# A vision tower with a tree layer and a routed expert layer: one program for both stages, buffers in dead tiles, a later set-up, and unread products on TensorE

## The chip, the core and the metric

The kernel runs on one core of a Trainium2 chip. The metric is device time in microseconds (us) of one execution; the median of the runs is compared. All data are float32, apart from a few 0/1 matrices and split biases in bfloat16.

## What is computed

2304 tokens (64 images of 36 patches, width 256) pass through five layers, each with a layer norm ahead of it:

```python
h = tokens(x)                      # layer norm, 768 -> 256, layer norm, position table
h = h + attn0(norm(h))             # 16 heads of 64, softmax, mixing of the heads, norm over the heads
h = h + tree(norm(h))              # 2048 tree nodes, silu, only the nodes on the path count, -> 256
h = h + attn1(norm(h))             # 16 heads of 16; the softmax rows are summed and scale v
h = h + experts(norm(h)) + shared(norm(h))   # 16 experts, the two best of each token; shared 704 wide
```

`experts` is `silu(x w1 + b1) * (x w3 + b3)`, times `w2`, plus `b2`, weighted by the token's two softmax scores.

## The kernel before

**Stage one (`phase1`)** takes the tokens in 8 blocks of 288 (8 images, three tiles of 96 rows). Each of the five engines has an order written out by hand (`PE_ORDER`, `ACT_ORDER`, `DVE_ORDER`, `POOL_ORDER`, `SP_ORDER`). A name is one step; `name>` is done one block ahead and `name<` one block behind, `name<<` two behind, so that a round holds the start of block r+1, the attention and tree of block r, and the second attention and shared layer of block r-1. Ahead of round 0 only the `>` steps of block 0 run; behind round 7 follow two rounds with what is left of the last blocks. Steps that the text speaks of:

- `patch`, `patchM`, `turnp0..2`, `embed0..1`, `turne`, `ln2`, `ln3`, `ln4`, `xA`, `qk0..7`: patches normed (VectorE), turned and multiplied (TensorE L800, L753), turned back (L760), normed twice on VectorE, turned again (L767), queries and keys (L822).
- `S0..3`, `T0..3`, `M0..3`, `Va/Vb`, `W0..3`: scores of a pair of images (L851), their transposes (L861), the mixing of heads (L871), values (L836), attention times values (L880).
- `leafP`, `leafT`, `leafX`, `q1a..c`, `s1_0..3`, `r1_0..3`, `o1P`, `o1T`, `o1X`: end of the tree layer and the second attention. `q1c` (v of the second attention, L753) waits for VectorE's first four steps of `s1_0`; the `s1` scores are L940, the `r1` products L951; `leafX` and `o1X` turn the normed rows (L767).
- `sh`, `up`, `lg`, `rk`, `shP`, `shT`, `shN`: shared layer, gates, ranks, the block's rows into `out`. `rk` scatters slot entries into DRAM (POOL L586). `count`, `place`, `list` build, in the last round, the table `tilei` that names each tile's expert and first slot.

Before any of it VectorE clears tiles and all eight PSUM banks, splits the expert biases into three bfloat16 parts (`parts`), waits until they lie in DRAM, folds the gain into `w_tok` and prepares small operands: 33 steps, each waiting for the one before. TensorE and ScalarE wait for all (`made`, `SETUP`).

**Stage two (`phase2`)** is a second block of programs with buffers of its own. 51 tiles of 128 sorted token slots: SP loads a tile's slot list (`Queue.load`, L185), POOL gathers its rows (L191), TensorE turns them (L1513), multiplies by the expert's `w1` and `w3` with the bias as a three-row product (L1518, L1520), turns the result (L1532) and multiplies by `w2` (L1542); POOL adds the scaled rows to `out` (L1479). The expert weights `we` come in by three prefetches in the last rounds of stage one, over tiles that are then dead. The first slot lists are asked for by step `slots`, two blocks behind, so after `shN` of the last block; the slot lists, the gathers ahead and the program of each engine follow that order.

Of the kernel before, what the change touches and what calls it, by code (L numbers as in the profile page):

```python
# [22 lines left out]
F32 = mybir.dt.float32  # L23
BF16 = mybir.dt.bfloat16
# [11 lines left out]
NB = B // IB  # L36
# [33 lines left out]
SPLIT = 12 + 5  # L70
SETUP = 28 + 5
LOOKED_UP = 2 * NT + 7
RT_STEPS = LOOKED_UP + 7
PLACED = 10


def layout(parts):

    at, out = 0, {}
    for name, width in parts:  # L80
# [7 lines left out]
                   ("pos", NT * D), ("minushalf", L), ("start", 1), ("token", 2 * NT)])  # L88


def constants():
# [20 lines left out]
    put("start", 128 * r[:, None])  # L112
    put("token", np.tile(r[:, None] + TT * np.arange(NT) - TB, (1, 2)))
# [22 lines left out]
def program(nc, dram, out_dram):  # L136
    ctx = ExitStack()
    with ctx:
# [25 lines left out]
        phase2(nc, dram, out_dram, bank, we, we_in, C, queue, bias_parts, semaphore)  # L164
# [42 lines left out]
def phase1(nc, dram, out_dram, bank, we, we_in, load, const, C, queue, bias_parts, semaphore):  # L207
    slots, token_x = queue.slots, queue.token_x
    ctx = ExitStack()
    with ctx:  # L210
# [15 lines left out]
        def columns(parts, start, n):  # L226
# [94 lines left out]
        place = big[0:TILES, 3, 0:2]  # L321
        soft = sb("soft", [128, H * L])
# [18 lines left out]
        small_in = semaphore("small_in")  # L341
        qkv_in = semaphore("qkv_in")
# [96 lines left out]
        first = [(w_tok[:, :, :], dram["w_tok"]), (const[:, :], dram["const"])]  # L439
        small = [  # L440
            (g_ln1[:, :], dram["g_ln1"]), (wx[:, :], dram["wx"]), (toward32, dram["toward"]),
# [29 lines left out]
        SP_ORDER = """load> prefetch< prefetch_more< sh0< prefetch_rest< slots<< shN<"""  # L471
# [15 lines left out]

        block = ctx.enter_context(nc.Block())

        @block.sync  # L490
        def _(sp):
# [4 lines left out]
            def steps(s, r):  # L496
# [47 lines left out]
            rounds(sp, SP_ORDER, steps)  # L544
            sp.wait_ge(spilled_h.sem, spilled_h.at(NB, 0))
# [4 lines left out]
        def _(pool):  # L550
# [8 lines left out]

            pool.wait_ge(first_in, 16 * len(first))  # L560
# [38 lines left out]
            rounds(pool, POOL_ORDER, steps)  # L599

        @block.scalar
        def _(act):
            def copy(dst, src, sem, **kw):
                nc.scalar.activation(dst, src, ACT.Identity, **kw).then_inc(sem.sem, 1)  # L604

            act.dma_start(b32, dram["b_e"]).then_inc(b_in, 16)
# [1084 lines left out]
```

## Time and profile before

| | |
|---|---|
| median of three runs | 1613.42 us (1611.09 to 1614.23) |
| the profiled execution: its own time, its span | 1613.75 us, 1611.9 us |
| TensorE matmuls busy | 1417.4 us, 88% of the span |
| VectorE, ScalarE, GpSimd busy | 753.6, 590.0, 438.7 us |
| mean granted TensorE clock | 0.927 (1.00 is 2.4 GHz) |
| first matmul | at 26.17 us |
| stage one's last matmul ends, stage two's first begins | 1317.2 us, 1334.9 us |

A time in the trace counts from the span's start. The granted clock is 1.00 at 2.4 GHz and 0.50 at 1.2 GHz; a window that holds both lies between. A float32 matmul shows as two records.

### The profile page before, as it was taken

The numbers are of one execution on the slowest core, as the hardware profiler recorded it, in microseconds if no ns is written. First come the engines' busy times: TensorE is split into PE (matmuls) and PEld (weight loads), VectorE is DVE, ScalarE is ACT, GpSimd is POOL, SyncE is SP. The second block draws the span as 40 slices with busy tenths as digits, with TensorE's granted clock in tenths as the row PEclk, the third lists the DMA queues.
The fourth block names the chain that finished last, engine by engine and source line by source line (L and its number), as shares of the span: only waits on it lengthen the run. The fifth ranks groups of instructions, "written<-read, shape, count | busy, mean of one in ns | idle before, by whom it ended". The sixth has DMA issues, their size and how long they took to land. (4 is left out here: it accounts for less than half of the span.)

```text
span 1611.9 us, 28292 instructions
## 1 busy us (share of the span) xinstructions
PE 1417.4 (88%) x10823; PEld 1003.4 (62%) x10823; DVE 753.6 (47%) x2030; ACT 590.0 (37%) x1269; POOL 438.7 (27%) x314
## 2 busy tenths in 40 slices
PE   2677898999899899989998998999597568999996
PEld 2545666767676776667676766766465445666664
DVE  4253364675567456555736664673443431222221
ACT  1231533462354246334614533462232212333332
POOL 0061241042214113320602332041101023455553
PEclk9788898999899999989999998999688678999999
DMA  7300000000001000000000010000009022333332
GB/s 263 122 5 18 1 23 1 9 8 23 2 9 30 1 9 8 23 2 9 9 23 9 2 30 1 9 8 1 8 25 371 8 73 35 53 54 51 53 52 35
DMA packets 30467, 59.57 MB, mean 37 GB/s; under 512 B 12890, under 2 KB 24298, under 8 KB 26959
## 3 DMA queue, kind: packets, MB, share of 16 engines
q1 hardware_dynamic: 17209, 44.01, 8.2%
q0 software_dynamic: 11328, 13.42, 5.0%
q8 instruction: 90, 1.47, 0.4%
q10 hardware_dynamic: 1798, 0.32, 0.1%
q14 instruction: 42, 0.34, 0.1%
HBM read 46.22 MB, written 12.11 MB: 36 GB/s over the span
## 5 line engine op out<-in xcount | busy, mean ns | idle before, releaser
L604 ACT ACTIVATE we<-bank 128x288 f32<-128x288 f32 (+3 forms) x400 | 182.4, 499 | 257.0 <-PE bank L822 93.9
L753 PE MATMUL bank<-xTB,we 128*128 128x288 f32 x704 | 215.1, 443 | 28.2 <-DVE big L1229 24.3
L580 POOL TENSOR_TENSOR var<-var,const 100x36 f32<-100x36 f32 x32 | 199.8, 6245 | 58.7 <-DVE we L1184 58.1
L753 PEld LDWEIGHTS bank<-xTB,we 128*128 128x128 f32 x704 | 135.2, 205 | 78.0 <-DVE big L1229 25.4
L1520 PE MATMUL bank<-we,xgT 128*128 x408 | 150.0, 491 | 0.0
L822 PE MATMUL bank<-we 128*128 128x288 f32 x512 | 136.8, 420 | 1.6 <-ACT we L604 1.6
L836 PE MATMUL bank<-we 128*101 128x512 f32 x256 | 124.2, 614 | 1.9 <-ACT we L604 1.7
L753 PE MATMUL bank<-big,we 128*128 128x288 f32 x512 | 125.5, 406 | 0.0
L1479 POOL DMA_INDIRECT out<-yx,slot x51 | 80.9, 1587 | 131.6 <-ACT yx L1601 108.2
L753 PE MATMUL bank<-we 128*128 128x288 f32 x448 | 114.7, 415 | 0.6 <-ACT we L604 0.6
L822 PEld LDWEIGHTS bank<-we 128*128 128x128 f32 x512 | 97.5, 196 | 27.8 <-ACT we L604 2.2
L753 PE MATMUL bank<-xTB,w_sh 128*128 128x288 f32 (+1 forms) x384 | 112.2, 436 | 3.0 <-ACT xTB L604 1.6
L753 PEld LDWEIGHTS bank<-big,we 128*128 128x128 f32 x512 | 96.7, 190 | 28.4 <-issue 2.3
L1619 DVE SCALAR_TENSOR_TENSOR ax<-ax,bank 128x352 f32<-128x352 f32 x51 | 26.6, 522 | 162.7 <-ACT ax L1589 162.7
L753 PEld LDWEIGHTS bank<-we 128*128 128x128 f32 x448 | 85.9, 195 | 23.7 <-issue 0.7
L1209 DVE SCALAR_TENSOR_TENSOR big<-bank,const,zb 128x288 f32<-128x288 f32 x128 | 66.2, 517 | 69.9 <-PE bank L788 63.4
L555 POOL TENSOR_SCALAR rsB<-mvB 96x3 f32<-96x3 f32 x16 | 4.5, 280 | 339.5 <-DVE mvB L1072 339.5
L1520 PEld LDWEIGHTS bank<-we,xgT 128*128 128x128 f32 x408 | 70.1, 191 | 38.8 <-issue 17.6
L604 ACT ACTIVATE zb<-bank,b_tree 128x288 f32<-128x288 f32 x128 | 63.0, 493 | 71.1 <-DVE big L1209 38.1
L753 PEld LDWEIGHTS bank<-xTB,w_sh 128*128 128x128 f32 (+1 forms) x384 | 68.6, 192 | 28.1 <-DVE big L1269 3.7
L575 POOL TENSOR_SCALAR var<-var 100x36 f32<-100x36 f32 x32 | 8.5, 265 | 274.0 <-DVE var L1176 274.0
L555 POOL TENSOR_SCALAR rsA<-mvA 96x3 f32<-96x3 f32 x24 | 4.7, 194 | 286.3 <-DVE mvA L1072 167.6
(170 smaller groups left out, 2239.2 us busy)
## 6 DMA issues: line engine op xcount, KB each, us to landing
we<-in_we SPq DMA_DIRECT2D x1, 11968.0 KB
we<-in_patches SPq DMA_DIRECT2D x8, 864.0 KB, 5.6
we<-in_we SPq DMA_DIRECT2D x1, 3264.0 KB
we<-in_w_qkv SPq DMA_DIRECT2D x1, 3072.0 KB
token_x<-xg SPq DMA_DIRECT2D x8, 288.0 KB, 2.6
out<-big SPq DMA_DIRECT2D x8, 288.0 KB, 2.6
we<-in_we SPq DMA_DIRECT2D x1, 2176.0 KB
we<-in_w_tree SPq DMA_DIRECT2D x1, 2048.0 KB, 15.7
```

Source lines behind the costliest of these rows:

```text
L555: nc.gpsimd.tensor_scalar(mid, var_ap, 1.0, eps, ALU.mult, ALU.add).then_inc(done.sem, 1)
L575: nc.gpsimd.tensor_scalar(var[:, 1, :], var[:, 0, :], 1.0 / H, 1e-3, ALU.mult, ALU.add).then_inc(mix_rstd.sem, 1)
L580: nc.gpsimd.tensor_tensor(var[:, 2, :], var[:, 1, :], minus[0:SP2, 0:L], ALU.pow).then_inc(mix_rstd.sem, 1)
L604: nc.scalar.activation(dst, src, ACT.Identity, **kw).then_inc(sem.sem, 1)
L753: last = nc.tensor.matmul(dst, weight[0:n, k, cols], x[0:n, k, :], start=k == 0, stop=k == chunks - 1)
L822: last = nc.tensor.matmul(bank[c % 2][:, 0:TB], w_qkv[:, k, c * 128:(c + 1) * 128], images[:, k, :, 0:L], start=k == 0, stop=k == DC - 1)
L836: last = nc.tensor.matmul(bank[n][0:VR, :], xTA[:, k, 2 * SLOT * p:2 * SLOT * p + VR], w_qkv[:, k, 2 * INNER + 512 * n:2 * INNER + 512 * ( ...
L1209: v.scalar_tensor_tensor(big[:, e, :], bank[7][:, 0:TB], C("right")[:, e % 2:e % 2 + 1], zb[:, e % 2, :], ALU.is_equal, ALU.mult).then_inc ...
L1479: nc.gpsimd.indirect_dma_start(out=out_dram, out_offset=bass.IndirectOffsetOnAxis(ap=slot[:, x.s, 0:1].bitcast(I32), axis=0), in_=yx[:, x. ...
L1520: last = nc.tensor.matmul(dst, xgT[:, x.k, m, :], weight(e, 128, a + m * INTER, INTER), start=False, stop=m == DC - 1)
L1619: v.scalar_tensor_tensor(ax[:, x.k, 0:INTER], ax[:, x.k, 0:INTER], 1.0, z1_bank[x.b], ALU.add, ALU.mult).then_inc(silu_done, 1)
```

## The change

Three things change together.

1. **One program.** `phase2` becomes `experts`, which returns a function per engine; each engine runs its own directly behind its stage-one steps. The tiles' buffers lie in tiles of stage one that are dead by then (`big`, `w_out1`); the rings of `ax` and `yx` have two places, not three. The clears ahead of stage two go away but for `ax`'s last column, now in `list`. The bias product is of 48 rows: `parts48` holds all experts' parts, and `which`, made in `list` by one more small matmul and one comparison, has ones in the three rows of a tile's expert. `parts48` is loaded ahead of the last weight prefetch. `slots` comes one round earlier, ahead of `shN`, and loads three lists instead of six. POOL waits until the last rows of stage one are in `out` before it goes on.
2. **Set-up.** VectorE clears only the banks, then takes block 0's patch statistics; `scale()` follows them, and `setup()` comes behind the norm of block 0's patches. GpSimd clears `xTA` and `prob`; `sc` is not cleared. The constants are loaded ahead of `w_tok`. SP stores the split biases behind all weights. TensorE waits for the banks at `turnp0`, for the scaled weights at `embed`, for the whole set-up at `xA`.
3. **Unread products.** `idle_products(b, n)` issues n matmuls of the identity with 256 columns of constants into a bank that nobody reads, at the head of the steps named in `chains` and `opening`, ahead of the step's own waits.

The order of the other steps stays.

```diff
-SPLIT = 12 + 5
-SETUP = 28 + 5
+BANKS = 8
+SCALED = BANKS + 7
+SPLIT = SCALED + 5
+SETUP = SPLIT + 10
+CLEARED = 2
 LOOKED_UP = 2 * NT + 7
 RT_STEPS = LOOKED_UP + 7
-PLACED = 10
+PLACED = 12
...
+    put("third", r[:, None] // 3)
...
+        early = big[:, 0:8, :].rearrange("p a t -> p (a t)")
+        late = big[:, 11:14, :].rearrange("p a t -> p (a t)")
+        axT = early[:, 0:3 * IC * 128].rearrange("p (k c t) -> p k c t", k=3, c=IC)
+        xgT = early[:, 1152:1152 + 3 * DC * 128].rearrange("p (k c t) -> p k c t", k=3, c=DC)
+        parts48 = early[0:3 * E_, 1920:1920 + INTER].bitcast(BF16)
+        which = early[0:3 * E_, 1920 + INTER:1920 + INTER + 26].bitcast(BF16)[:, 0:TILES]
+        ax = late[:, 0:2 * (INTER + 1)].rearrange("p (k n) -> p k n", k=2)
+        yx = w_out1
...
-        first = [(w_tok[:, :, :], dram["w_tok"]), (const[:, :], dram["const"])]
+        first = [(const[:, :], dram["const"]), (w_tok[:, :, :], dram["w_tok"])]
...
-        SP_ORDER = """load> prefetch< prefetch_more< sh0< prefetch_rest< slots<< shN<"""
+        SP_ORDER = """load> prefetch< prefetch_more< sh0< prefetch_rest< slots< shN<"""
...
+        tiles = experts(nc, out_dram, bank, we, we_in, parts48, which, xgT, ax, axT, yx, ident, queue, semaphore)
...
+                    sp.dma_start(parts48, bias_parts.rearrange("e (k n) -> (e k) n", k=3)).then_inc(we_in, 16)
...
-                    for t in range(XG):
+                    for t in range(AHEAD):
...
-                        sp.wait_ge(made, SPLIT)
-                        sp.dma_start(bias_parts, parts.rearrange("e k n -> e (k n)")).then_inc(parts_out, 16)
                         sp.wait_ge(small_in, 16 * len(small))
                         sp.dma_start(w_qkv[:, :, :], dram["w_qkv"]).then_inc(qkv_in, 16)
                         sp.dma_start(att[:, :, :, :].rearrange("q g m i -> q (g m i)"), dram["att_sums"]).then_inc(qkv_in, 16)
                         for dst, src in rest:
                             sp.dma_start(dst, src).then_inc(rest_in, 16)
+                        sp.wait_ge(made, SPLIT)
+                        sp.dma_start(bias_parts, parts.rearrange("e k n -> e (k n)")).then_inc(parts_out, 16)
...
+            tiles.sync(sp)
...
+            nc.gpsimd.memset(xTA[:, :, :], 0.0).then_inc(cleared, 1)
+            nc.gpsimd.memset(prob[:, :, :], 0.0).then_inc(cleared, 1)
...
+            pool.wait_ge(spilled_h.sem, spilled_h.at(NB, 0))
+            tiles.gpsimd(pool)
...
-            act.wait_ge(made, SETUP)
...
+            tiles.scalar(act)
...
+            def idle_products(b, n):
+
+
+                for _ in range(n):
+                    nc.tensor.matmul(bank[b][:, 0:256], ident, const[:, 0:256], start=True, stop=True)
+
+            chains = {"xA": (0, 1, 18), "leafX": (NB - 1, NB - 1, 9), "o1X": (NB - 2, NB - 1, 9), "s1_0": (0, NB - 1, 4),
+                      "q1c": (0, NB - 1, 5), "r1_1": (NB - 2, NB - 1, 3), "r1_2": (NB - 2, NB - 1, 4), "r1_3": (NB - 2, NB - 1, 3)}
+            opening = {"S1": 2, "S2": 2, "T1": 2, "T2": 2, "M1": 2, "T3": 5, "M2": 2, "W0": 2, "W1": 3, "W2": 2, "W3": 4}
...
-            pe.wait_ge(made, SETUP)
...
+                if s in chains and chains[s][0] <= r <= chains[s][1]:
+                    idle_products(2, chains[s][2])
+                if s in opening and r == 0:
+                    idle_products(6, opening[s])
...
+                        if r == 0:
+                            pe.wait_ge(made, BANKS)
...
+                    if r == 0:
+                        pe.wait_ge(made, SETUP)
+                        pe.wait_ge(cleared, CLEARED)
...
+                    nc.tensor.matmul(bank[0][0:3 * E_, 128:128 + TILES], place[:, 0:1].to_broadcast([TILES, 3 * E_]), ident[0:TILES, 0:TILES],
+                                     start=True, stop=True)
...
+            pe.wait_ge(placed, PLACED)
+            tiles.tensor(pe, lambda: pe.wait_ge(hB_ready.sem, hB_ready.at(NB - 1, 3 * NT)))
...
-            step(v.memset(load[:, :], 0.0))
-            step(v.memset(sc[:, :, :], 0.0))
-            step(v.memset(prob[:, :, :], 0.0))
-            step(v.memset(xTA[:, :, :], 0.0))
...
+            def scale():
+
+                dve.wait_ge(gain_in, 16)
+                dve.wait_ge(first_in, 16 * len(first))
+                for k in range(KP):
+                    step(v.tensor_scalar(w_tok[:, k, :], w_tok[:, k, :], g_ln1[:, k:k + 1], None, ALU.mult))
+                step(v.memset(load[:, :], 0.0))
+                assert n[0] == SCALED
...
+            def setup():
+
+                dve.wait_ge(b_in, 16)
+                for k in range(3):
+                    step(v.tensor_copy(parts[:, k, :], b32))
+                    if k < 2:
+                        step(v.tensor_tensor(b32, b32, parts[:, k, :], ALU.subtract))
+                assert n[0] == SPLIT
+                dve.wait_ge(small_in, 16 * len(small))
+                step(v.tensor_reduce(wm[:, 0:1], wx[:, :], X, ALU.add, negate=True))
...
                         v.bn_aggr(mvA[:, j, :], stA[:, j, :]).then_inc(patch_stats.sem, 1)
+                    if r == 0:
+                        scale()
...
                         norm(patch[:, j, :], patch[:, j, :], mvA, rsA, j, patch_norm)
+                    if r == 0:
+                        setup()
...
+                    put(v.tensor_scalar(which, bank[0][0:3 * E_, 128:128 + TILES], C("third", 3 * E_), None, ALU.is_equal))
+                    put(v.memset(ax[:, :, INTER:INTER + 1], 2.0))
...
-            sp.dma_start(bias[:, :, :], bias_parts.rearrange("e (k n) -> k e n", k=3)).then_inc(bias_in, 16)
-            for t in range(XG, TILES):
...
-            v.memset(ones3[:, :], 1.0).then_inc(made, 1)
-            v.memset(ax[:, :, INTER:INTER + 1], 2.0).then_inc(made, 1)
-            v.memset(axT[:, :, :, :], 0.0).then_inc(made, 1)
-            v.memset(a_bank[:, :], 0.0).then_inc(made, 1)
...
+def experts(nc, out_dram, bank, we, we_in, parts48, which, xgT, ax, axT, yx, ident, queue, semaphore):
+    RING = 3
...
+    def sync(sp):
+        for t in range(AHEAD, TILES):
+            if t >= SLOT_RING:
+
+                sp.wait_ge(y_added, (t - SLOT_RING + 1) * 16)
+            queue.load(sp, t)
+        sp.wait_ge(y_added, 16 * TILES)
...
+    def tensor(pe, last_rows_read):
+
+        pe.wait_ge(we_in, 16 * 4)
...
+            nc.tensor.matmul(dst, which[:, x.t:x.t + 1].to_broadcast([3 * E_, 128]), parts48[:, b:b + INTER], start=True, stop=False)
...
+            if not x.has(1):
+                last_rows_read()
...
+            if x.has(2):
+                act.wait_ge(a_turned, x.t - 1)
+            nc.scalar.activation(ax[:, x.b, 0:INTER], z1_bank[x.b], ACT.Tanh, scale=0.5).then_inc(tanh_done, 1)
...
+            if x.has(2):
+                act.wait_ge(y_added, (x.t - 1) * 16)
+            nc.scalar.activation(yx[:, x.b, :], y_bank[x.b], ACT.Copy, scale=slot[:, x.s, 1:2]).then_inc(y_ready, 1)
```

Left out are the copies of the other functions of `phase2` into `experts`, which only change `x.k` into `x.b` where a ring has two places, and the remaining set-up steps, which move as they are.

## Rows read from the trace of the kernel before

**Rows 1.** The granted clock in 40 equal slices of the span, in tenths.

```profile
PEclk9788898999899999989999998999688678999999
```

**Rows 2.** Windows: length, busy PE PEld DVE ACT POOL (x), PEclk, DMA share, GB/s.

```profile
414.00:429.00 15.00, 10.68 (x217) 8.52 (x218) 10.92 (x31) 3.52 (x9) 8.48 (x11) 0.66 0.02 3
...
1238.50:1239.00 0.50, 0.00 (x0) 0.00 (x0) 0.48 (x2) 0.00 (x0) 0.00 (x0) 0.76 0.87 279
...
1236.00:1299.00 63.00, 39.07 (x368) 28.86 (x367) 24.96 (x87) 13.86 (x29) 7.74 (x10) 0.62 0.17 61
```

**Rows 3.** Waits of TensorE in the whole span: us in total, times, longest.

```profile
PE bank L940 <- issue: 25.1, 12, 3.1
PE bank L753 <- DVE big L1229: 24.3, 8, 4.4
...
PE bank L767 <- DVE xg L1075: 15.9, 3, 5.3
```

**Rows 4.** Waits of TensorE in rounds 1 to 6 alone (255 to 1010 us).

```profile
PE bank L753 <- DVE big L1229: 23.1, 6, 4.4
```

**Rows 5.** Timeline of the start: start us, us, engine, what [idle before <-releaser].

```profile
1.86 0.43 SPq L523 DMA_DIRECT2D const<-in_const  x1
...
3.63 0.48 DVE L1037 MEMSET bank<- 128x512 f32 x1 [0.18 <-DVE we L1035]
...
14.28 2.29 DVE L1049 TENSOR_SCALAR we<-we,g_ln 128x256 f32<-128x256 f32 x6 [2.03 <-DMA bias_parts<-big]
...
19.27 2.85 DVE L1101 BATCH_NORM_STATS2 stA<-we 96x6 f32<-96x384 f32 x6
...
24.17 1.85 DVE L1075 TENSOR_SCALAR we<-we,mvA,rsA 96x768 f32<-96x768 f32 x3 [1.55 <-POOL rsA L558]
...
26.17 1.19 PE L800 MATMUL bank<-const,we 96*128 96x96 f32 x6 [26.17 <-DVE we L1075]
```

**Rows 6.** DMA issues of the start: KB each, median us to landing.

```profile
const<-in_const SPq DMA_DIRECT2D x1, 640.5 KB, 9.1
```

**Rows 7.** Timeline of block 0 behind its norm.

```profile
49.77 1.22 PE L767 MATMUL bank<-const,we 96*128 96x96 f32 x6 [9.98 <-DVE we L1075]
...
56.03 0.41 ACT L604 ACTIVATE we<-bank 128x288 f32<-128x288 f32 x1 [1.51 <-PE bank L822]
...
60.85 0.41 ACT L604 ACTIVATE we<-bank 128x288 f32<-128x288 f32 x1 [0.56 <-PE bank L822]
```

**Rows 8.** Timeline of round 0, TensorE.

```profile
82.59 3.11 PE L836 MATMUL bank<-we 128*101 128x512 f32 x4
...
90.69 0.65 PE L861 MATMUL bank<-const,we 100*128 100x100 f32 x5 [3.09 <-ACT we L604]
```

**Rows 9.** Timeline of round 2, TensorE.

```profile
408.94 2.10 PE L753 MATMUL bank<-xTB,we 128*128 128x288 f32 x8
...
414.18 1.75 PE L940 MATMUL bank<-big 64*36 64x36 f32 x127 [2.48 <-issue]
...
420.35 4.21 PE L753 MATMUL bank<-xTB,we 128*128 128x288 f32 x8 [2.59 <-DVE big L1229]
```

**Rows 10.** Timeline between the stages.

```profile
1309.26 1.06 POOL L586 DMA_INDIRECT slots<-entry,spot  x1 [0.30 <-issue]
...
1316.37 0.86 PE L760 MATMUL bank<-const,soft 128*96 128x128 f32 x6 [0.59 <-ACT soft L604]
...
1319.98 6.38 SPq L185 DMA_DIRECT2D slot<-slots  x6
1322.54 1.01 POOL L191 DMA_INDIRECT xg<-token_x,slot  x1 [12.21 <-issue]
...
1334.91 0.66 PE L1513 MATMUL bank<-const,xg 128*128 128x128 f32 x2 [17.68 <-DMA bias<-bias_parts]
```

**Rows 11.** All 51 gathers, L191, issue to landing.

```profile
DMA to landing us min/median/max: 2.6/2.8/3.8
```

**Rows 12.** The bias product of stage two, L1518: ns min/median/max.

```profile
L1518 PEldq FUSED_REGOPS  x102: 46/46/46, 1336.0 to 1592.6; - x102
```

More of the change, by code:

```diff
@@ L87 @@
                    ("head4", 4), ("right", 2), ("below", TT), ("below16", E_), ("iota", E_),
-                   ("pos", NT * D), ("minushalf", L), ("start", 1), ("token", 2 * NT)])
+                   ("pos", NT * D), ("minushalf", L), ("start", 1), ("third", 1), ("token", 2 * NT)])
 def constants():
@@ L341, in phase1 @@
         small_in = semaphore("small_in")
+        gain_in = semaphore("gain_in")
+        cleared = semaphore("cleared")
         qkv_in = semaphore("qkv_in")
@@ L632, in steps @@
                 if s == "xA":
+                    if r == 0:
+                        act.wait_ge(made, SETUP)
                     act.wait_ge(xA_turned.sem, xA_turned.at(r, 1))
@@ L1030, in step @@
                 dve.wait_ge(made, n[0])
-            step(v.memset(load[:, :], 0.0))
-            step(v.memset(sc[:, :, :], 0.0))
-            step(v.memset(prob[:, :, :], 0.0))
-            step(v.memset(xTA[:, :, :], 0.0))
             for i in range(8):
                 step(v.memset(bank[i][:, :], 0.0))
-            dve.wait_ge(b_in, 16)
-            for k in range(3):
-                step(v.tensor_copy(parts[:, k, :], b32))
-                if k < 2:
-                    step(v.tensor_tensor(b32, b32, parts[:, k, :], ALU.subtract))
@@ L1043, in _ @@
-            assert n[0] == SPLIT
-            dve.wait_ge(parts_out, 16)
-            dve.wait_ge(small_in, 16 * len(small))
-            dve.wait_ge(first_in, 16 * len(first))
-            for k in range(KP):
-                step(v.tensor_scalar(w_tok[:, k, :], w_tok[:, k, :], g_ln1[:, k:k + 1], None, ALU.mult))
-            step(v.tensor_reduce(wm[:, 0:1], wx[:, :], X, ALU.add, negate=True))
-            step(v.tensor_scalar(wm[:, 1:2], wm[:, 0:1], 1.0 / H, None, ALU.mult))
-            step(v.tensor_scalar(wx[:, :], wx[:, :], wm[:, 1:2], None, ALU.add))
@@ L1054, in _ @@
-            step(v.tensor_tensor(mix8[:, :, :], wx[:, :].unsqueeze(1).to_broadcast([128, IG, H]),
-                                 C("query").unsqueeze(2).to_broadcast([128, IG, H]), ALU.mult))
-            step(v.tensor_scalar(b_tree2[:, :], b_tree[:, :], 0.5, None, ALU.mult))
-            step(v.tensor_scalar(b_sh12[:, :], b_sh1[:, :], 0.5, None, ALU.mult))
-            for c in range(DC):
-                step(v.tensor_scalar(b_k1[:, c, :], C("head4"), b_in1[:, 2 + c:3 + c], None, ALU.mult))
@@ new lines, in setup @@
+            def setup():
[7 more added lines that the diff above has]
+                step(v.tensor_reduce(wm[:, 0:1], wx[:, :], X, ALU.add, negate=True))
+                step(v.tensor_scalar(wm[:, 1:2], wm[:, 0:1], 1.0 / H, None, ALU.mult))
+                step(v.tensor_scalar(wx[:, :], wx[:, :], wm[:, 1:2], None, ALU.add))
+                step(v.tensor_tensor(mix8[:, :, :], wx[:, :].unsqueeze(1).to_broadcast([128, IG, H]),
+                                     C("query").unsqueeze(2).to_broadcast([128, IG, H]), ALU.mult))
+                step(v.tensor_scalar(b_tree2[:, :], b_tree[:, :], 0.5, None, ALU.mult))
+                step(v.tensor_scalar(b_sh12[:, :], b_sh1[:, :], 0.5, None, ALU.mult))
+                for c in range(DC):
+                    step(v.tensor_scalar(b_k1[:, c, :], C("head4"), b_in1[:, 2 + c:3 + c], None, ALU.mult))
+                step(v.tensor_scalar(b_q1[:, :], b_in1[:, 0:2], 0.25, None, ALU.mult))
+                step(v.tensor_copy(toward[:, :], toward32))
+                v.tensor_copy(token[:, :, :], C("token", TT).rearrange("p (e j) -> p e j", e=2)).then_inc(made, 1)
+                dve.wait_ge(made, SETUP + 1)
+                assert n[0] == SETUP, n[0]
@@ L1192, in steps @@
                     e = int(s[1:])
+                    if r == 0 and e == 0:
+                        dve.wait_ge(parts_out, 16)
                     if e % 2 == 0:
```

346 lines of the change are left out of this document (154 added, 192 removed).

## The prediction

> **What bounds the kernel now.** I read the granted clock in 40 slices first: it is below full in more than half of them, in every round and above all at 1130 to 1300 us [rows 1]. The reader is to see a repeated dip, not a slow kernel. Windows of 3 us around each dip then showed what stands there: TensorE waits, the clock falls to 0.50, and the work behind the wait runs at half rate for some microseconds. One such window holds 10.68 us of matmuls in 15 us at a mean clock of 0.66; the last one holds 39.07 us in 63 us at 0.62 [rows 2]. The list of TensorE's waits says which step each belongs to: `s1_0` (L940), `q1c` (VectorE's `big`, L1229), `o1X`, `r1` [rows 3, 4]. In between TensorE is busy all the time, so in rounds 0 to 6 it sets the pace; in the two last rounds and at both ends a chain over all engines does. The timelines of the start and of the stage boundary give the two longest waits, 26.17 us and 17.68 us [rows 5, 10].
>
> What half rate costs is read from the same code at both clocks. Eight records of a projection take 4.21 us after the wait in round 2 and 2.10 us before it [rows 9]. ScalarE's copies of `qk` follow each other every 1.51 + 0.41 = 1.92 us at the low clock and every 0.56 + 0.41 = 0.97 us at the high one; each is two products of 288 columns [rows 7]. An unread product of 256 columns is thus 0.97/2 x 256/288 = 0.43 us, or 0.85 us at the low clock.
>
> **The start.** VectorE's chain up to the first matmul has the clears, the splitting of the biases, a wait of 2.03 us for their store, scaling 2.29, small set-up, statistics 2.85, norm 1.85 [rows 5]. In the new order the eight bank clears end at 0.81 + 8 x 0.66 = 6.1 us, statistics from about 7.1 (the patches were issued first) to 10.4. `scale()` needs the constants and `w_tok`: both were in by 1.86 + 9.1 = 11.0 us, and their swap leaves the sum of bytes as it is [rows 5, 6]. Scaling and the small clear end at 13.4; GpSimd's root, free from 11.0, is ready by 12.3; the norm ends at 15.3. First matmul at 15.4 instead of 26.17, **10.7 us**. The set-up moved behind the norm (3.4 us of splitting, 2.7 of small steps) ends at 21.5, while TensorE is in `turnp` and `embed` until 28; `ln2`, queued behind it on VectorE, is not delayed. Without that cover it would cost its 6 us. `xA` comes at 39 us, and `w_qkv`, issued as before when the small loads are in, is there. GpSimd's two clears run before the constants land. The stored biases come behind all weights on SP, which nobody needs before the tree layer of block 0.
>
> **Block 0 and 1, `xA`.** Before each TensorE waits 9.98 us (the second 9.56) [rows 7]. 18 products fill 7.7 us of it. If the clock holds, the turn takes 0.66 instead of 1.22 and the first `qk` chunks lose nothing: 3.8 us for block 0, 2.2 for block 1.
>
> **Round 0.** 28 products, 12.0 us, stand ahead of 11 steps. Most gaps hold them: `T3` had 3.09 us for 2.1 [rows 8]. Behind `S2`, `M3` and `Va3` there is none or half, so `T1`, `M1`, `W1`, `W3` come 0.4 to 1.3 us later, 3.4 in all. Against it about 10 us of half-rate loss go away (a row of it: 3.11 us for four `Va` records that take 1.9 at the full clock). On the chain I find **6 us**.
>
> **Rounds 1 to 6.** 4 products (1.7 us) in the 2.48 us before `s1_0`; 5 (2.1) ahead of `q1c`, where the six waits sum to 23.1 us, 2.6 to 4.4 each [rows 4, 9]. They fit; nothing is queued later. `q1c` then falls from 4.21 to 2.1, the turn behind it from 1.17 to 0.66, `s1_2` by 0.3: 2.4 us a round, as TensorE is on the path behind it, **14 us**.
>
> **The last two rounds.** There q1c's wait is only (24.3 - 23.1)/2 = 0.6 us [rows 3, 4], so the 5 products make it 0.6 to 1.1 us late, and give 2.0 back. `s1_2` 0.6, two `r1` (1.1 us at the low clock) 0.5 each, `o1P` with its copies 2.0, the turn at `o1X` 0.6 (5.3 us of wait for 3.8 of products), shared layer and gates 2 + 1: 8.6 us, and 10.9 in the last, with `leafX` and `q1a` [rows 2, 3]. Together **19.5**.
>
> **The boundary.** Before, the lists are issued at 1319.98, behind `shN`; POOL gathers at 1322.54, 2.56 later; the barrier and the bias load then hold TensorE to 1334.91. Now SP needs the table (about 1310.6) and the scatters, the last issued at 1309.26 + 1.06 and landing, like a gather, 2.8 later: about 1313 [rows 10, 11]. List and gather, 2.56 + 2.8, put block rows at 1318, when TensorE ends at 1317.2. So 17 us less, less nothing for the weights (their load ran until about 1309). POOL then waits for `shN`'s rows, some 1321.2, and gathers tile 3 at 1322.5, needed only at 1332. The first tile also ran at the low clock: 2.4. **19.4 us.** Rings of two cost nothing: `ax` is free as soon as TensorE turns it; an add is issued and landed 4.5 us after its `yx`, a tile takes 5.1.
>
> **The sum.** 10.7 + 6.0 + 6 + 14 + 19.5 + 19.4 = 75.6 us if the clock holds everywhere. It may not: 2.3 us stay idle ahead of `xA` and of some `q1c`, 1.4 ahead of `o1X`, and at 1238.8 us it fell 1.4 us after the last product. I take off 1 for `xA`, 1 for round 0, 2 in rounds 1 to 6, 2.5 in the last two: 69 us. Span 1611.9 - 69 = 1542.9; the execution lies 1.85 above its span (1613.75), and the median 0.33 below it: **1544 us**.
>
> Below the full clock the mean is 0.927, so (1 - 0.927)/0.5 x 1611.9 = 235 us of the span are at half clock. The Trainium skill ("TensorE: Matmul & The Clock Gate", section Terms) prices throttled time at itself times one minus the ratio, an estimate of 118 us. This trace does not bear that out as time to be won: most of it is idle waiting, and my steps find 45 to 50.
>
> **The rivals.**
> - *The clock still falls in the gaps that stay* (0.21). For it: the fall after 1.4 us, and `s1` scores of 64x36 that kept no clock. Against: the fill leaves over half of each gap busy. Then `xA` gives 3 instead of 5, rounds 1 to 6 8 instead of 12, the last two 12 instead of 17: 1555.
> - *The boundary keeps a wait* (0.09): scatters that land later, or a gather behind them. Each us late is a us; 8 gives 1552.
> - *Stage two gets a shorter tile* (0.08): the bias product's address is no longer computed, 46 ns x 102 = 4.7 us [rows 12]: 1539. Its sign may turn if 48 rows with a broadcast load slower; by the same row 5 us either way is the bound, 0 my value.
> - *The start doesn't move* (0.03), as the loads are the bound: 1555.
> - *Slower* (0.02): the products run at the low clock. Then they overrun: `xA` 15.4 for 9.98, `q1c` 4.3 for 0.6, and so on through the list, 54 us in all against 27.7 that start and boundary give: 1640. It decides once more than half of that overrun is real. Against: `embed`, dense products too, raises the clock in the start.
> - *All half-clock time comes back* (0.01), by the windows' mean clock: 235 x 0.5 + 28 = 146 us, 1468. The rule cited above would have it so.
>
> **The numbers.** The forecast's own case has 0.56, its range 1535 to 1553. For 8 in 10 I take 1530 to 1562, which holds the first four cases and the start. Faster by over 0.2% (what this measurement can tell, some 3 us) 0.97, the same 0.01, slower 0.02.
>
> **What would show it.** First matmul near 15.4; mean clock of 0.97 or more, with 1.00 behind each `q1c`, and those eight records at 2.1 us; no window at 0.50 in 1060 to 1240; TensorE idle under 2 us between the stages; a tile of 5.1 us as before. A `q1c` at 4.2, a first `xA` behind 15 us of products, or a first turn of stage two more than 3 us after stage one's last matmul would prove it wrong.

## The result and the profile after

The median is 1570.89 us (four runs, 1567.79 to 1577.77) against 1613.16 us for the kernel before on the same chip (1611.09 to 1614.23): a ratio of 0.9745, with a 95% interval of 0.973 to 0.976. The forecast was 1544 us with a range of 1530 to 1562. The direction was right; the gain was 42 us and not 69, and the time lies outside the range.

The profiled execution has a span of 1571.6 us and a mean granted clock of 0.976 (0.927 before). The clock of its page, in 40 slices, against [rows 1]:

```profile
PEclk9799999999999999999999999999999989999999
```

The dips of rounds 1 to 7 have gone from the slices. What is left is in the start and at the end of stage one. The list of TensorE's waits over the whole span (us in total, times, longest), against [rows 3, 4]:

```profile
PE bank L838 <- DVE we L1125: 17.1, 2, 15.9
PE bank L865 <- DMA we<-in_att_sums: 12.6, 1, 12.6
PE bank L786 <- DVE big L1285: 12.2, 6, 2.1
PE bank L983 <- issue: 9.7, 11, 1.4
...
PE bank L800 <- DVE xg L1125: 4.2, 3, 1.4
...
PE bank L1556 <- DMA xg<-token_x,slot: 3.4, 1, 3.4
```

`q1c` (L786 behind L1285) now waits 12.2 us in six times, not 23.1; `s1_0` (L983) and `o1X` (L800 behind `xg`) have shrunk in the same way. One row is new and, apart from the 15.9 us ahead of the first matmul of all, the longest: the first `qk` product waits 12.6 us for a load, `att_sums`.

**Where the 40.3 us of the span came from.** Five points of TensorE's timeline can be found in both traces. The third and fourth columns are their times, the fifth is what the stretch that ends there gave, the last is what the prediction had for that stretch after its deductions for the clock (of the 1 us for `xA`, 0.6 is taken off in the first row and 0.4 in the second).

| stretch | its end | before | after | gained | predicted |
|---|---|---|---|---|---|
| start, block 0 | first score `S0` | 71.10 | 69.34 | 1.8 | 13.9 |
| round 0, block 1's `xA` | `S0` of round 1 | 171.63 | 168.16 | 1.7 | 6.8 |
| rounds 1 to 6 | `S0` of round 7 | 1030.24 | 1015.43 | 11.3 | 12 |
| last rounds | stage one's last turn | 1316.37 | 1290.20 | 11.4 | 17 |
| boundary | first turn of stage two | 1334.91 | 1294.50 | 14.2 | 19.4 |

The last column sums to 69.1, the measured one to 40.4. Stage two itself changed nothing: the first turns of its tiles come 5.11 us apart in both traces (1402.91 and 1408.02 after, 1402.25 and 1407.36 before). So four of five terms were clearly too large, and the first alone holds 12 of the 29 us. The timeline of the start, against [rows 5, 7], start us, us, engine, what, [idle before <- releaser]:

```profile
14.55 0.35 SPq L542 DMA_DIRECT2D we<-in_att_sums  x1
14.94 0.38 SPq L544 DMA_DIRECT2D we<-in_w_out  x1
15.37 13.79 SPq L544 DMA_DIRECT2D we<-in_w_tree  x1
...
15.92 3.68 PE L838 MATMUL bank<-const,we 96*128 96x96 f32 x18 [15.92 <-DVE we L1125]
...
37.40 0.69 PE L800 MATMUL bank<-const,we 96*128 96x96 f32 x6 [1.95 <-DVE we L1125]
50.69 11.52 PE L865 MATMUL bank<-we 128*128 128x288 f32 x37 [12.61 <-DMA we<-in_att_sums]
```

The first matmul comes at 15.92 (15.4 was forecast), block 0's turn at `xA` 12.4 us earlier than before and at the full clock. Then everything stands until 50.69, only 1.1 us before the 51.79 of the kernel before. The gain of the start was made and lost again inside 14 us.

The timeline of the boundary, against [rows 10]:

```profile
1282.50 0.92 POOL L604 DMA_INDIRECT slots<-entry,spot  x1 [0.30 <-issue]
...
1288.66 2.67 SPq L188 DMA_DIRECT2D slot<-slots  x3
1290.20 0.86 PE L793 MATMUL bank<-const,soft 128*96 128x128 f32 x6 [0.59 <-ACT soft L624]
...
1291.30 1.00 POOL L194 DMA_INDIRECT xg<-token_x,slot  x1 [7.87 <-issue]
...
1294.50 0.66 PE L1556 MATMUL bank<-const,xg 128*128 128x128 f32 x2 [3.44 <-DMA xg<-token_x,slot]
```

The wait of 17.68 us is now 3.44. The lists are issued 5.2 us after the end of the last scatter's issue (1282.50 + 0.92 to 1288.66), not 2.8. The list of SP's waits and the list of its instructions split this:

```profile
SPq L527 <- DMA slots<-entry,spot: 12.1, 1, 12.1
...
L187 SPq TENSOR_LOAD <-tilei x51: 262/268/468, 1287.7 to 1507.4; - x51
```

SP needs the table, which VectorE had done by 1284.3, and the scatters; its wait ends with the scatters, and at 1287.7 it reads the table's first entry into a register, so 4.3 us after the end of the last issue. From there to the list's issue it takes another 1.0 us. List and gather then take 5.8 us (1288.66 to 1294.50).

### The profile page after: what moved, and what is told of

Same layout as the page of the kernel before. It is cut to its first block and busy times, and to the rows that moved or that the text cites. A ratio compares the mean times of both kernels' runs of the same rounds, so it can differ in the third digit from the quotient of the medians.

```text
span 1571.6 us, 28915 instructions
## 1 busy us (share of the span) xinstructions
PE 1460.1 (93%) x11191; PEld 1043.3 (66%) x11191; DVE 749.6 (48%) x2025; ACT 589.7 (38%) x1269; POOL 439.7 (28%) x316
## 5 line engine op out<-in xcount | busy, mean ns | idle before, releaser
L786 PE MATMUL bank<-xTB,we 128*128 128x288 f32 x704 | 204.1, 426 | 16.0 <-DVE big L1285 12.2
L598 POOL TENSOR_TENSOR var<-var,const 100x36 f32<-100x36 f32 x32 | 199.9, 6246 | 58.7 <-DVE we L1238 58.1
L786 PEld LDWEIGHTS bank<-xTB,we 128*128 128x128 f32 x704 | 129.3, 196 | 64.2 <-DVE big L1285 14.6
L1563 PE MATMUL bank<-we,big 128*128 x408 | 150.3, 491 | 0.0
L865 PE MATMUL bank<-we 128*128 128x288 f32 x512 | 136.4, 419 | 13.4 <-DMA we<-in_att_sums 12.6
L786 PE MATMUL bank<-big,we 128*128 128x288 f32 x512 | 125.5, 406 | 0.0
L879 PE MATMUL bank<-we 128*101 128x512 f32 x256 | 120.0, 597 | 0.3 <-ACT we L624 0.2
L1525 POOL DMA_INDIRECT out<-w_out,slot x51 | 80.9, 1586 | 125.8 <-ACT w_out L1641 116.1
L786 PEld LDWEIGHTS bank<-big,we 128*128 128x128 f32 x512 | 96.7, 190 | 28.4 <-issue 2.3
L786 PE MATMUL bank<-we 128*128 128x288 f32 x448 | 112.5, 409 | 0.6 <-ACT we L624 0.6
L786 PE MATMUL bank<-xTB,w_sh 128*128 128x288 f32 (+1 forms) x384 | 110.0, 430 | 3.0 <-ACT xTB L624 1.6
L1653 DVE SCALAR_TENSOR_TENSOR big<-big,bank 128x352 f32<-128x352 f32 x51 | 26.6, 522 | 162.6 <-ACT big L1629 162.6
L786 PEld LDWEIGHTS bank<-we 128*128 128x128 f32 x448 | 84.6, 192 | 22.9 <-issue 0.7
L1563 PEld LDWEIGHTS bank<-we,big 128*128 128x128 f32 x408 | 70.1, 191 | 38.8 <-issue 17.6
L768 PE MATMUL bank<-const 128*128 128x256 f32 x366 | 88.5, 388 | 0.0
L786 PEld LDWEIGHTS bank<-xTB,w_sh 128*128 128x128 f32 (+1 forms) x384 | 67.3, 189 | 27.1 <-DVE big L1325 3.5
## 6 DMA issues: line engine op xcount, KB each, us to landing
we<-in_w_tree SPq DMA_DIRECT2D x1, 2048.0 KB, 26.6
```

The lines of the kernel that those rows point to most:

```text
L598: nc.gpsimd.tensor_tensor(var[:, 2, :], var[:, 1, :], minus[0:SP2, 0:L], ALU.pow).then_inc(mix_rstd.sem, 1)
L768: nc.tensor.matmul(bank[b][:, 0:256], ident, const[:, 0:256], start=True, stop=True)
L786: last = nc.tensor.matmul(dst, weight[0:n, k, cols], x[0:n, k, :], start=k == 0, stop=k == chunks - 1)
L865: last = nc.tensor.matmul(bank[c % 2][:, 0:TB], w_qkv[:, k, c * 128:(c + 1) * 128], images[:, k, :, 0:L], start=k == 0, stop=k == DC - 1)
L879: last = nc.tensor.matmul(bank[n][0:VR, :], xTA[:, k, 2 * SLOT * p:2 * SLOT * p + VR], w_qkv[:, k, 2 * INNER + 512 * n:2 * INNER + 512 * ( ...
L1525: nc.gpsimd.indirect_dma_start(out=out_dram, out_offset=bass.IndirectOffsetOnAxis(ap=slot[:, x.s, 0:1].bitcast(I32), axis=0), in_=yx[:, x. ...
```

## The experiments

Eight kernels, in two groups; each group had runs of the kernel before beside it (median 1613.52 and 1613.0). Ratios are to that kernel, of four runs each, so they can be compared with each other and with the 0.9745 of the changed kernel.

| kernel | median us | ratio (95%) |
|---|---|---|
| e1, change without products | 1596.95 | 0.9895 (0.9879 to 0.9912) |
| e2, products alone | 1586.5 | 0.9832 (0.9805 to 0.9859) |
| e3, `att_sums` load in two parts | 1562.12 | 0.9675 (0.9658 to 0.9691) |
| e4, more products | 1563.78 | 0.9696 (0.968 to 0.9712) |
| e5, own semaphore for `att_sums` | 1562.58 | 0.9684 (0.9668 to 0.97) |
| e6, without the opening's products | 1582.94 | 0.9811 (0.9794 to 0.9827) |
| e7, two places for GpSimd's root | 1570.71 | 0.9739 (0.972 to 0.9757) |
| e8, e3 + e4 + e7 | 1551.63 | 0.9616 (0.96 to 0.9632) |

**e1, the change without the products.** The `if s in chains` and `if s in opening` lines go:

```diff
-                if s in chains and chains[s][0] <= r <= chains[s][1]:
-                    idle_products(2, chains[s][2])
-                if s in opening and r == 0:
-                    idle_products(6, opening[s])
```

> The changed kernel without any unread product; all else stays. Theory (losses by landmarks): program and set-up alone give 1.8 us up to the first scores and 14.2 at the stage boundary, the products gave 24, so the ratio to before is 0.990 (about 1597 us) and the mean clock near 0.93 again. Rival: the products only fill time that was free anyway and the gain is the boundary's and the start's; then the time stays at 0.975 to 0.98.

**e2, the kernel before with the products alone.** The same four lines, `idle_products`, `chains` and `opening` put into the kernel before.

> The kernel before with the unread products and nothing else of the change. Theory: they give what the landmarks show, 24.5 us, and some 3.8 more in block 0, where the kernel before isn't held by a transfer: 1585 us, ratio 0.983. Rival: they help only in the joined program; then 0.99 or more.

Measured: e1 gains 16.6 us, e2 27.0; together 43.6, against 42.3 for the whole change in its own comparison. The two parts hardly touch each other. Rounds 1 to 6 show that the clock is the products' doing alone: one window over them, of the kernel before, of e1, of e2 and of the changed kernel, one after the other (length, busy PE PEld DVE ACT POOL, granted clock, DMA share, GB/s):

```profile
255.00:1010.00 755.00, 710.08 (x6387) 520.66 (x6389) 440.96 (x1222) 323.50 (x692) 195.61 (x136) 0.96 0.04 11
```
```profile
255.00:1010.00 755.00, 710.21 (x6397) 520.77 (x6397) 440.91 (x1222) 323.46 (x691) 195.41 (x136) 0.96 0.04 11
```
```profile
255.00:1010.00 755.00, 732.88 (x6571) 539.24 (x6570) 446.84 (x1236) 326.56 (x697) 195.44 (x136) 0.99 0.05 11
```
```profile
255.00:1010.00 755.00, 733.17 (x6574) 539.07 (x6573) 447.61 (x1239) 326.76 (x697) 195.44 (x136) 0.99 0.04 11
```

Busy time of TensorE rises by 23 us, which is the 6 x 9 products, and the rounds get shorter all the same.

**e3, the load of `att_sums` in two parts.** `att_sums` has 101 rows of 4608 bytes. One transfer becomes two, of 96 and of 5 rows:

```diff
-                        sp.dma_start(att[:, :, :, :].rearrange("q g m i -> q (g m i)"), dram["att_sums"]).then_inc(qkv_in, 16)
+                        for q in (slice(0, 96), slice(96, VR)):
+                            sp.dma_start(att[q, :, :, :].rearrange("q g m i -> q (g m i)"), dram["att_sums"][q, :]).then_inc(qkv_in, 16)
...
-                            pe.wait_ge(qkv_in, 32)
+                            pe.wait_ge(qkv_in, 48)
```

> The changed kernel with the load of att_sums (101 rows) as two, of 96 and 5 rows. Theory: as one transfer it goes through one of the 16 DMA engines at 25 GB/s, lands at 50.6 us and holds the first qk; split, it lands before 38 us, the wait of 12.6 us goes, the first qk run at the full clock, and the time falls by 13 to 15 us to about 1556 (ratio 0.965). Rival: all 16 engines are full with weights until 50 us anyway, so the split load lands late too and the time stays within 3 us.

**e5, an own semaphore.** The load stays in one part, but `qk0` waits for `w_qkv` alone; `att_sums` is awaited where it is first read, in round 0:

```diff
-                        sp.dma_start(att[:, :, :, :].rearrange("q g m i -> q (g m i)"), dram["att_sums"]).then_inc(qkv_in, 16)
+                        sp.dma_start(att[:, :, :, :].rearrange("q g m i -> q (g m i)"), dram["att_sums"]).then_inc(sums_in, 16)
...
-                            pe.wait_ge(qkv_in, 32)
+                            pe.wait_ge(qkv_in, 16)
...
+                    if r == 0 and p == 0:
+                        pe.wait_ge(sums_in, 16)
...
+                    if r == 0 and p == 0:
+                        dve.wait_ge(sums_in, 16)
```

> The changed kernel; the load of att_sums stays one transfer, but has a semaphore of its own that is awaited where its rows are first used (the first scaling of the attention matrix and the first product with it), and the first qk wait for w_qkv alone. Theory: what cost 12.6 us was the wait for this one load, not the bandwidth; the first qk start near 39 us as in the split, S0 at 58, and the time is that of the split, 1560 to 1563. Rival: w_qkv itself was as late, and the time stays at 1570.

Both take the new wait away whole. The first `qk` and the first `S0` in e3's trace:

```profile
39.97 17.47 PE L866 MATMUL bank<-we 128*128 128x288 f32 x64 [0.87 <-ACT we L625]
58.03 0.78 PE L895 MATMUL bank<-we 64*36 64x36 f32 x64 [0.59 <-ACT we L625]
```

`S0` is at 58.03 in e3 and 57.59 in e5, after 69.34 in the changed kernel and 71.10 in the one before: 11.3 and 11.8 us come back there, so nearly all that the first term lacked. The ratios are better by 0.0070 and 0.0061, 11 and 10 us. e3's gain is thus less than the 13 to 15 us that I had expected of it.

Why the load is slow can be read from a few rows. They are the window 24 to 26 us of the kernel before, where hardly anything but this load seems to be under way, and the same window of e3 (columns as above), then SP's issue of `w_tree`, the second load behind it, in e3:

```profile
24.00:26.00 2.00, 0.00 (x0) 0.00 (x0) 1.83 (x3) 0.00 (x0) 0.06 (x1) 1.00 0.06 25
```
```profile
24.00:26.00 2.00, 2.00 (x10) 1.57 (x9) 0.00 (x0) 0.41 (x1) 0.00 (x0) 1.00 1.04 247
...
15.64 0.50 SPq L545 DMA_DIRECT2D we<-in_w_tree  x1
```

A share of 0.06 is one of the 16 DMA engines; it moves 25 GB/s, so that 454.5 KB take some 19 us even alone. SP's issue of `w_tree` took 13.79 us in the changed kernel and takes 0.50 in e3; in the kernel before it was the issue of `w_out`, right behind `att_sums`, that took 12.03. The Trainium skill ("DMA: Bandwidth & Descriptors", section Why a DMA increments its semaphore by 16 and not by 1) says that a transfer is spread over the largest number of engines up to 16 that divides its slowest dimension. 101 is a prime, 96 is not: by that rule one engine against 16. The share of 0.06 agrees; in e3's window other loads move too, so there the 16 can't be told apart.

Only this load has packets of 4608 bytes, one for each row. In the traces the 101 packets run from 23.1 to 49.8 us in the kernel before, from 23.1 to 49.7 in the changed one, from 23.7 to 50.3 in e5, and from 22.8 to 26.4 in e3. So the load came in no later than before the change. The changed kernel's wait ended 1 us after the last packet; in the kernel before TensorE reached `qk` only at 51.79, about 1 us later than that, and no row shows a wait.

**e7, a second place for GpSimd's root.** In round 0 a root of 6.13 us on GpSimd (L598) starts only when VectorE has read the one before; e7 gives `var` a fourth row:

```diff
-var = sb("var", [SP2, 3, L])
+var = sb("var", [SP2, 4, L])
...
-                    if p:
-                        pool.wait_ge(att_ready.sem, att_ready.at(r, 2 * p))
+                    if p >= 2:
+                        pool.wait_ge(att_ready.sem, att_ready.at(r, 2 * (p - 1)))
```

> The changed kernel with two places for GpSimd's root (var[:, 2 + p % 2]), so that root p waits for the scaling of pair p-2, not p-1. Theory of the pace of round 0: three roots come 1.4 us sooner each, round 0 and perhaps the round without an older block get 3 to 4 us shorter, 1567; rounds 1 to 6 stay, as TensorE has no gap there. Rival: the root isn't on the path of round 0: no change.

The second and third root, in the changed kernel and in e7:

```profile
91.40 6.12 POOL L598 TENSOR_TENSOR var<-var,const 100x36 f32<-100x36 f32 x1 [2.44 <-DVE we L1238]
99.98 6.12 POOL L598 TENSOR_TENSOR var<-var,const 100x36 f32<-100x36 f32 x1 [0.86 <-DVE we L1238]
```
```profile
89.44 6.12 POOL L598 TENSOR_TENSOR var<-var,const 100x36 f32<-100x36 f32 x1
97.32 6.60 POOL L598 TENSOR_TENSOR var<-var,const 100x36 f32<-100x36 f32 x1
```

In the kernel before and in the changed one alike, the four roots start within 27.3 and 27.0 us (84.09 to 111.42; 81.57 to 108.55). In e7 it is 23.6 (81.96 to 105.60), and `W2`, which waits for VectorE's step behind the root's (2.27 us in the changed kernel), comes at 107.97, not 109.86. `S0` of round 1 comes at 165.71, not 168.16. So round 0 was set by this chain at its end and not by TensorE at half rate, and 2.5 us of it can be had. The total stayed where it was and missed the 1567 expected (0.9739 and 0.9745, intervals that overlap): at round 7 0.5 us of the lead was left (`S0` at 1014.90). Most of it went at the head of round 1, where the granted clock of 168 to 182 us is 0.51 in e7 and 0.76 in the changed kernel; how the clock comes to differ follows.

**e4, more products.** Ahead of `q1c` 9 and not 5 (rounds 1 to 6), ahead of `leafX` and `o1X` 12 and not 9, ahead of `xA` 22 and not 18, and 7 new ones ahead of stage two's first tile:

```diff
-                    idle_products(2, chains[s][2])
+                    idle_products(2, 9 if s == "q1c" and r < NB - 2 else chains[s][2])
...
-            chains = {"xA": (0, 1, 18), "leafX": (NB - 1, NB - 1, 9), "o1X": (NB - 2, NB - 1, 9), "s1_0": (0, NB - 1, 4),
+            chains = {"xA": (0, 1, 22), "leafX": (NB - 1, NB - 1, 12), "o1X": (NB - 2, NB - 1, 12), "s1_0": (0, NB - 1, 4),
...
             pe.wait_ge(placed, PLACED)
+            idle_products(2, 7)
```

> The changed kernel with more unread products where the waits had room: 9 instead of 5 ahead of q1c in rounds 1 to 6, 12 instead of 9 at leafX and o1X, 22 instead of 18 at xA, 7 new ones between the stages. Theory (the clock fell in what stayed idle): rounds 1 to 6 give 4 us, the shared layers and gates of the last two blocks 5, the first tile 2: about 1560, ratio 0.968, and clock 0.985. Rival: the clock is at its floor from other causes (small matmuls between), or the products overrun the waits: no change or slower than the changed kernel.

It gains 7 us in its time (0.9696 against 0.9745, 8 us by the ratios), less than forecast. Why it gains shows in two rounds of the changed kernel that run the same code. `q1c` in rounds 2 and 3:

```profile
414.45 2.21 PE L786 MATMUL bank<-xTB,we 128*128 128x288 f32 x8 [2.05 <-DVE big L1285]
...
557.16 3.86 PE L786 MATMUL bank<-xTB,we 128*128 128x288 f32 x8 [2.06 <-DVE big L1285]
```

The same ten records of products stand ahead (L768), the wait is 2.05 and 2.06 us, and in one the eight records take 2.21 us and in the other 3.86. Behind the one the clock falls: the granted clock of 556 to 558 is 0.78 and of 558 to 560 is 0.50 (1.2 GHz), while 414 to 416 has 1.00. The round with the fall takes 144.4 us (`s1_0` at 550.99 and 695.35), the one without 142.7 (408.28 and 550.99). In the changed kernel this is so in three rounds of six, in e3 in two, in e5 and e7 in three, in e6 in four. A wait of about 2 us (1.6 to 2.4) was left ahead of `q1c` in all thirty, so 15 of 30 such waits let the clock fall. e4 leaves 0.3:

```profile
407.56 4.15 PE L768 MATMUL bank<-const 128*128 128x256 f32 x18
412.04 2.21 PE L786 MATMUL bank<-xTB,we 128*128 128x288 f32 x8 [0.33 <-DVE big L1286]
...
561.90 0.19 PE L983 MATMUL bank<-big 64*36 64x36 f32 x1 [0.27 <-issue]
562.55 0.19 PE L983 MATMUL bank<-big 64*36 64x36 f32 x1 [0.46 <-issue]
563.18 0.72 PE L983 MATMUL bank<-big 64*36 64x36 f32 x36 [0.44 <-issue]
```

There `q1c` takes 2.21 us in all six rounds, and the clock behind it stays at 1.00. Of rounds 2 to 6 (`S0` to `S0`) four take 142.6 to 142.8 us; the one from 438.91 to 583.42 takes 144.5 at the full clock behind `q1c`, with three gaps inside `s1` scores that the profile puts on nothing (the last three rows). What these gaps are is open.

The last rounds show the same, with one fall of another kind. The clock of 1126 to 1156, where `o1X` of the last block but one lies, in the changed kernel and in e4:

```profile
1126.00:1156.00 30.00, 24.74 (x230) 19.43 (x228) 15.79 (x57) 5.28 (x12) 1.08 (x2) 0.89 0.04 11
```
```profile
1126.00:1156.00 30.00, 25.07 (x244) 19.73 (x243) 16.32 (x61) 6.78 (x14) 1.08 (x2) 1.00 0.04 12
```

The wait ahead of that `o1X` was 1.38 us long in the changed kernel and is gone in e4. But shortly before this window e4 has a fall that the changed kernel doesn't have:

```profile
1118.00:1128.00 10.00, 7.66 (x31) 5.35 (x33) 3.05 (x8) 1.88 (x4) 0.45 (x1) 0.66 0.00 0
```

It stands around a gap of 1.70 us in the middle of the unread products ahead of `q1c`, which the profile puts on nothing. From 1110 to 1160 the mean clock is 0.93 in both kernels; past 1126 e4 has no fall until stage two is nearly done. And block 1's `xA`, which still waits 1.77 us and runs its first chunks at 0.71 in the changed kernel (152 to 156), has no wait and 1.00 in e4; `S0` of round 1 comes at 166.68, not 168.16. At the boundary the clock stays at full: the first turn of stage two takes 0.41 us and not 0.66, and from that turn to the end of the span it is 274.5 us (1286.63 to 1561.1) and not 277.1. The changed kernel's windows there, and e4's timeline:

```profile
1284.00:1286.00 2.00, 2.00 (x9) 1.24 (x7) 0.21 (x2) 0.00 (x0) 0.00 (x0) 1.00 0.01 0
...
1294.00:1296.00 2.00, 1.03 (x3) 0.39 (x3) 0.00 (x0) 0.38 (x1) 0.81 (x1) 0.60 0.73 196
1296.00:1298.00 2.00, 2.00 (x5) 1.17 (x4) 0.00 (x0) 0.00 (x0) 0.89 (x1) 0.50 0.15 30
```
```profile
1275.18 0.92 POOL L604 DMA_INDIRECT slots<-entry,spot  x1 [0.30 <-issue]
1281.12 2.65 SPq L188 DMA_DIRECT2D slot<-slots  x3
...
1286.63 0.41 PE L1557 MATMUL bank<-const,xg 128*128 128x128 f32 x2
```

**e6, without the opening's products.**

```diff
-                if s in opening and r == 0:
-                    idle_products(6, opening[s])
```

> The changed kernel without the 28 unread products of round 0. Theory (round 0 is paced by GpSimd's four roots in a row, 8.57 us from one to the next in both kernels, so a faster TensorE wins only at its start and end): 1.5 us slower, about 1572, hardly to be told from the changed kernel. Rival, my first reckoning: they are worth 6 us, so 1577.

This missed: 12 us slower than the changed kernel by the medians and 11 by the ratios, not 1.5. By round 1 it is 2.1 behind (`S0` of round 1 at 170.25, not 168.16), but 1.0 of that lies ahead of the first `S0` (70.30, not 69.34), where the code is the same; round 0 itself took 1.1 us more, as expected. Another 5.5 are lost in rounds 1 to 6 (`S0` of round 7 at 1023.03, not 1015.43), where the code is the same as in the changed kernel. There `q1c` finds its 2 us wait and a fallen clock in four rounds and not in three, and in one a gap of 0.99 us appears within the `s1` scores:

```profile
418.09 3.88 PE L786 MATMUL bank<-xTB,we 128*128 128x288 f32 x8 [2.05 <-DVE big L1283]
427.97 0.40 PE L981 MATMUL bank<-big 64*36 64x36 f32 x11 [0.99 <-issue]
...
563.71 2.21 PE L786 MATMUL bank<-xTB,we 128*128 128x288 f32 x8 [2.05 <-DVE big L1283]
```

Another 3 us are lost between there and stage two (1305.06, not 1294.50). It looks as if a wait that is left lets the clock fall or not by when it comes, and a shift of 2 us early on moves many of them. The four runs of e6 lie within 1.4 us, so it isn't scatter from run to run. That the loss would shrink to the 2 us of round 0 if all the waits were filled was not tried; until it is, "the leftover waits decide" is what the traces suggest for e6, not shown.

**e8, e3, e4 and e7 together.**

> The changed kernel with the split load, more products (as in e4, the last wait filled too) and two places for the root. Theory: e3 gave 9 us, e4 7, e7 3, and they concern different stretches: about 1552, ratio 0.962. Rival: the gaps interact (the first xA no longer covers a transfer, a warm clock is had only once): 1558 or more.

1551.63 us, 0.9616 (0.96 to 0.9632): the fastest kernel of this study, 1.3% faster than the changed one. `S0` comes at 55.85, `S0` of round 1 at 149.78, stage two at 1274.57. Whether e7's shorter round adds to the total isn't shown: the gains of e3 and e4 alone (0.0070 and 0.0049) would give 0.9626, which lies in e8's interval, and e3 with e4 was not run without e7. One of its rounds (423.40 to 569.40) still takes 146.0 us, with two of the unnamed gaps and a fall of the clock behind them.

## Why the prediction was right in direction and wrong in size

**The start, 10.7, and block 0's `xA`, 3.8.** Each was nearly right by itself: the first matmul gained 10.25 us, the turn at `xA` runs in 0.69 us and not 1.22. The step that failed is the sentence "`xA` comes at 39 us, and `w_qkv`, issued as before when the small loads are in, is there". It named one of the two loads for which `qk` waits. The other, `att_sums`, was in only about 1 us ahead of its use in the kernel before (its last packet at 49.8, about 1 us more until a wait would have ended, `qk` at 51.79), so it had no row among the waits, and the change did not bring it sooner. This was 12.1 us of the 29. e3 and e5 gave 11.3 and 11.8 back at `S0`. My list of rivals had "the start doesn't move" with 0.03; it was this one in effect, by a load that I hadn't looked at.

**Round 0, 6, and block 1's `xA`, 2.2: 8.2 less 1.4, measured 1.7.** The half-rate loss in round 0 was put on TensorE's path. TensorE's steps did get faster (four `Va` records take 1.88 us, 3.11 before), but the end of the round is set by the chain of four roots on GpSimd and VectorE's use of each, 27.3 us before and 27.0 after for three spacings, which hardly moved. e7 shows 2.5 us behind this chain. Block 1's `xA` kept a wait of 1.77 us, and the clock fell in it; e4 shows 1.5 us for that. e8 has both: it runs the stretch from `S0` to `S0` in 93.9 us, the changed kernel in 98.8, and the forecast came to 93.7. So nearly all of the 5.1 us shortfall lay in these two.

**Rounds 1 to 6: 12 forecast, 11.3 measured.** Right, but not in the way it was told. The parts that the prediction names for a round (2.1, 0.5 and 0.3) add up to 2.9 and not to the 2.4 that it carried on. The products fitted (waits of 2.1 at most are left, none is overrun) and each `q1c` that keeps its clock gives 2.6 us a round before to after (145.3 us for the round from 304.41 to 449.73, 142.7 now); but the leftover of 2 us still loses the clock in three rounds of six. A part that was summed too small and falls that were counted too few met near the right number, which is luck.

**The last two rounds: 17 forecast, 11.4 measured.** The gaps left ahead of `o1X` and `leafX` (1.38 to 1.45 us) still let the clock fall (mean 0.89 in the window above, 0.88 in 1262 to 1290). I had seen a fall after 1.4 us in the trace and took 2.5 us off for it; it cost 5.6 more. e4's last rounds, with 3 products more at those places, are at 1.00 in both windows. From `S0` of round 7 to the last turn of stage one the changed kernel takes 274.8 us and e4 271.4 (1011.51 to 1282.87), so 3.4 of the 5.6 lay there, and perhaps more, as e4 has a fall of its own at 1118 to 1128. The rest is open. This was the rival "the clock still falls in the gaps that stay" (0.21), which had 12 for this term.

**The boundary: 19.4 forecast, 14.2 measured, and 2.4 for the first tile not had.** The step that failed is "the scatters, the last issued at 1309.26 + 1.06 and landing, like a gather, 2.8 later". Counted as there, from the end of the issue, SP could go on 4.3 us later in the changed kernel, 4.0 in e4, 5.2 in e5 and 6.1 in e3. The gathers' 2.8 [rows 11] is counted from the start of an issue, and by that count the scatters took 5.2, 4.9, 6.2 and 7.0. The gather brings rows of DRAM into `xg`, the scatter writes into DRAM, and the row of the one was no price for the other. Behind the landing SP needs 1.0 us to read the table, which the prediction put at nothing, and list and gather took 5.8, not 5.4. These three make 3.0 us, against the 2.8 by which the gap between the stages (4.3 us from last turn to first turn, 18.5 before) missed its 17. The DMA engines are nearly idle in that time (a share of 0.00 to 0.02 from 1284 to 1290), so it isn't bandwidth; in e3 nothing at all moved in the last 5 us of SP's wait:

```profile
1273.00:1278.00 5.00, 5.00 (x20) 3.01 (x18) 0.00 (x0) 0.50 (x1) 0.00 (x0) 1.00 0.00 0
```

The Trainium skill ("DMA: Bandwidth & Descriptors", section Anatomy of one DMA) says that a transfer's completion waits for a write receipt, which can take surprisingly long when the target is HBM; these rows fit that, but no run here took it apart. Why it is 6.1 in one kernel and 4.0 in another is open, too. The last weight load is issued just ahead of the scatters (1275.12), and whether it delays them was not tried. For this stretch the rival "the boundary keeps a wait" (0.09) was the right one. Its 3.44 us also let the clock fall, so the first tile runs at 0.50, as before; e4, which fills the wait, shows that tile's 2.4 to be about right (2.6).

**What held.** The mechanism of the products: 0.43 us for one (36 records in 7.94 us ahead of block 1's `xA` in e3 are 0.44), the overruns, the gains of products and of the rest (e1 and e2) as independent parts. The rings of two and the bias product of 48 rows cost nothing and gain nothing: 5.11 us a tile in both kernels. That not all half-clock time comes back held as well: the mean clock rose from 0.927 to 0.976, so half-clock time fell from 235 us to (1 - 0.976)/0.5 x 1571.6 = 75. Those 160 us would be an estimated 80 by the rule cited in the prediction; the products alone gave 27.

**Where the range failed.** The four steps missed in one direction, and the range had allowed for one at a time. A chain that is shortened at its head meets every wait that had been hidden behind the head, and so a sum of full gains is nearer to an upper bound than to a middle.

## What to carry to other kernels

When work at the head of a chain moves earlier by x us, list the landing time of every load and every other input that the next x + some us of the chain read, not only those that the trace of before shows as waited for: an input that landed 1 us ahead of its use leaves only that 1 us of the gain. Fill an idle gap on TensorE whole or expect nothing from it for certain: waits cut to about 2 us kept the clock in 15 of 30 cases, and waits of 0.3 us in all six `q1c` of e4. And price a scatter by a scatter: if the trace has no row that waits for one, take the gather's as the lower bound and leave room above it, and add what the waiting engine does before its own issue.

## What the runs showed of the hardware

- A load of 101 rows of 4608 bytes kept one DMA engine of 16 busy at 25 GB/s (a share of 0.06), its packets ran over 26.6 us beside other loads, and an issue behind it on SP took 13.79 us. As 96 + 5 rows the packets ran over 3.5 us and the same issue took 0.50.
- Two waits of TensorE of the same length in the same code, 2.05 and 2.06 us, one with the clock at 1.00 behind it and one at 0.50; 15 of 30 such waits in five traces had the fall. When a round comes seems to decide it; what of that matters was not found.
- Indirect scatters into DRAM were seen as landed 4.9 to 7.0 us after the start of the last one's issue (4.0 to 6.1 after its end), with DMA engines idle, where gathers took 2.6 to 3.8 from the start [rows 11]. SP then took 1.0 us to read a table entry and issue the next load.
- Unread products were not seen to slow anything else: 23 us more of them in rounds 1 to 6 left the mean step of VectorE (0.361 us before, 0.362 with them) and of ScalarE (0.468, 0.469) where it was, and e2 shows their gain on the kernel before with nothing else changed.
